# A vision-transformer block on eight cores: three groups of experts, a split weight transfer, an earlier gate and an earlier turn of the class row

## The chip, the cores and the metric

The kernel runs on the 8 cores of one Trainium2 chip; each core takes 4 of 32 images and all of the weights, and the cores don't talk to each other. A core has TensorE (PE) for matrix products, VectorE (DVE), ScalarE (ACT) and GpSimd (POOL) for the rest, and SyncE (SP), which here only issues DMAs; the engines run their own instruction streams in order and wait for each other by semaphores. The metric is the device time in microseconds of the slowest core.

## What is computed

```python
h = patches(x) @ W_proj.T + b_proj                 # 64 patches of each image, 192 wide
h = concat([cls_tok, h])                           # one class token ahead of the 64
h = h + attention(layernorm(h))                    # 12 heads of 64, causal, softmax, W_O, b_O
n = layernorm(h)
s = sigmoid(n @ gate_weight.T)                     # 8 experts in 4 groups of 2
# of s + gate_bias: the best 2 groups, of these the best 2 experts; cw = their s, divided by their sum
y = sum over e of cw[e] * (silu(n @ w1[e].T) * (n @ w3[e].T)) @ w2[e].T
z = (silu(n @ sw1.T) * (n @ sw3.T)) @ sw2.T        # a shared expert for every token
h = h + y + z
```

All experts are computed for all tokens, and the weights `cw` (zero for most) are applied at the end. The class token is the same in every image, and the causal mask lets it see only itself, so it is one row for the whole core.

## The kernel before

A core's 256 patch tokens are two tiles of 128 (two images each), `t` = 0 and 1; the class row goes beside them as one more column. Every width of 192 is split over the contraction into a part of 128 rows (functions that end in `_a`) and one of 64 rows (`_d`); float32 products run as two passes each. Everything is written out by hand: each engine has one block of code whose order is the order of its queue, and all waits are written as `wait_ge`.

**Front.** SP (line 184) issues the pixels with the patch weights (`first`, three pieces; `second`, two), then the weights of queries and keys in two blocks, one for each half of the heads: `wqk[:, 0]` (line 191; it ends with the biases of Q, K and V) and `wqk[:, 1]` (line 193, after a wait for pixels), then `wv`, `wo`, the hidden weights `wffn` and the down weights `w2`. TensorE embeds both tiles, turns the normalised tile 0, and runs `queries_and_keys_a(0)` (line 328), which waits for block 0 and for ScalarE's copy `x_a`, and `queries_and_keys_d(0)`.

**Attention's end.** TensorE runs `project(0)`, `attend(1)`, `project(1)`, then `turn_tile(0)` of the second layer norm and the turn of the class row (lines 583 to 586). ScalarE copies the turned tile to `x2_a` once the semaphore `x2_turned` is at 3; VectorE copies `x2_d`.

**Feed-forward.** The hidden layers of the 9 experts (0 is the shared one) are eight entries of the list `FFN`, line 159: entry 0 is experts 0 to 2 for tile 0 and the class column, entry 1 the same experts for tile 1, and entries 2 to 7 are one expert each (3 to 8) for all 257 columns. `hidden_a(n)` fills two PSUM banks (with w1 and w3), `hidden_d(n)` adds the other 64 rows and signals `f_done`; ScalarE applies silu, and VectorE's `product(n)` multiplies and signals `f_prod`. Entry n from 4 on reuses banks, so its a passes wait for `f_prod` at n - 3, and entry 3 takes the gate's bank, after `gate_exp`.

The gate of tile 0, tile 1 and the class row (`gate_a(g)`, `gate_d(g)` with g = 0, 1, 2; line 476) goes to one bank; `gate_d(1)` signals `gate_done`, ScalarE takes the exponential (line 715) and loads the table for silu, and VectorE computes the routing in 16 small steps (`route`, line 817), with `product(0)` after the 8th and `product(1)` after the 15th; the weights are in `g_w`. For the class gate (g = 2) GpSimd first copies the class column over 128 columns (`cxb`, lines 272 to 275).

**Down.** TensorE's `down(c, t)` makes one product for each expert and tile; VectorE adds each to `y_out`, weighted (`add_down`, line 862). For the class row GpSimd multiplies and adds the down weights itself (line 278), in three shares of three experts:

```python
for c0, prod in ((0, 1), (3, 5), (6, 8)):
    c1 = c0 + 3
    pool.wait_ge(f_prod, prod)
```

It then signals `ysum_done`; TensorE sums over the partitions with a product by ones (`class_down`, line 529). In TensorE's order `class_down` stands ahead of the last expert's two `down`; in VectorE's, the class row's addition (line 923) stands ahead of the last two `add_down`; SP stores the class row first.

Of the kernel before, what the change touches and what calls it, by code (L numbers as in the profile page):

```python
# [12 lines left out]
P = 128  # L13
# [4 lines left out]
SUM_EPS = 1e-06  # L18


def vit_tower(nc, first, second, rows, rows_b, w_qk, w_v, w_o, w_ffn, w_2, out):

# [4 lines left out]
    DR = D - P  # L29
# [3 lines left out]
    NR = NE - 1  # L33
# [7 lines left out]
    HF = HH * P  # L41
# [5 lines left out]
    with ExitStack() as ctx:  # L47
        def sb(name, shape, dt=F32):
            return ctx.enter_context(nc.sbuf_tensor(name, shape, dt))

        def sem(name):
            return ctx.enter_context(nc.semaphore(name))
# [4 lines left out]
        def bank(n):  # L57
            return pair[n // 2][:, n % 2, :]
# [12 lines left out]
        wqk = sb("wqk", [P, 2, 3 * HF + 24])  # L71
# [7 lines left out]
        gate_w = wqk[:, 1, 3 * HF:3 * HF + 2 * NR].rearrange("p (a e) -> p a e", e=NR)  # L79
# [6 lines left out]
        xn1, xn2 = (sb(n, [P, NT, 2 * P]) for n in ("xn1", "xn2"))  # L86
# [11 lines left out]
        x2_a, x2_d = (sb(n, [P, TC]) for n in ("x2_a", "x2_d"))  # L98
# [15 lines left out]
        cxb = sb("cxb", [P, 2, P])  # L114
# [13 lines left out]
        d_pix0 = [sem(f"d_pix0_{n}") for n in range(3)]  # L128
        d_pix1 = [sem(f"d_pix1_{n}") for n in range(2)]
        d_qk = [sem(f"d_qk{n}") for n in range(2)]  # L130
        d_ffn = [sem(f"d_ffn{n}") for n in range(3)]
        d_brow, cst_zero, brow_zero, cst_set, cvrow_kept, cv_turned = (sem(n) for n in (
            "d_brow", "cst_zero", "brow_zero", "cst_set", "cvrow_kept", "cv_turned"))
# [11 lines left out]
        s_done, s_max, s_shifted, s_exp, s_sum, p_done, p_turned, pt_kept = (sem(n) for n in (  # L145
            "s_done", "s_max", "s_shifted", "s_exp", "s_sum", "p_done", "p_turned", "pt_kept"))
        z_done, z_act, z_dve, wo_done, xn2_done, x2_turned, x2_act, x2_dve, cxb_done = (sem(n) for n in (
            "z_done", "z_act", "z_dve", "wo_done", "xn2_done", "x2_turned", "x2_act", "x2_dve", "cxb_done"))
# [21 lines left out]
        def tile_columns(t):  # L170
            return slice(0, P) if t == 0 else slice(P + 1, TC)
# [12 lines left out]
        @block.sync  # L184
        def _(sp):
            for n in range(3):
                sp.dma_start(pix0[:, 2 * n:2 * n + 2, :], first[n]).then_inc(d_pix0[n], 16)
            for n in range(2):
                sp.dma_start(pix1[:, 3 * n:3 * n + 3, :], second[n]).then_inc(d_pix1[n], 16)

            sp.dma_start(wqk[:, 0, :], w_qk[0]).then_inc(d_qk[0], 16)
            sp.wait_ge(d_pix0[1], 16)
            sp.dma_start(wqk[:, 1, :], w_qk[1]).then_inc(d_qk[1], 16)
            sp.wait_ge(d_pix0[2], 16)
            sp.dma_start(wv[:], w_v).then_inc(d_v, 16)
            sp.wait_ge(d_pix1[0], 16)
            sp.dma_start(wo[:], w_o).then_inc(d_o, 16)
            sp.wait_ge(d_pix1[1], 16)
            for n in range(3):
                sp.dma_start(wffn[:, n, :], w_ffn[n]).then_inc(d_ffn[n], 16)  # L200
            sp.dma_start(w2[:], w_2).then_inc(d_w2, 16)

            sp.wait_ge(yc_kept, 1)
            sp.dma_start(out[0:IMG, :], c_out[:]).then_inc(stored, 16)
            sp.wait_ge(y_added, NT * NE - 1)
            sp.dma_start(out[IMG:IMG + P, :], y_out[:, 0, :]).then_inc(stored, 16)
            sp.wait_ge(y_added, NT * NE)
            sp.dma_start(out[IMG + P:IMG + 2 * P, :], y_out[:, 1, :]).then_inc(stored, 16)
            sp.wait_ge(stored, 48)

        @block.gpsimd
        def _(pool):
# [27 lines left out]
            nc.gpsimd.tensor_copy(mask_b[:], mask[:]).then_inc(consts, 1)  # L240
            inverse_deviation(mv1[:, 0, 1:2], ln1[0], 3)
            inverse_deviation(mv1[:, 1, 1:2], ln1[1], 3)
            pool.wait_ge(d_qk[0], 16)
            nc.gpsimd.tensor_copy(k[:, :, :, NQ], bk.unsqueeze(2).to_broadcast([P, HP, IMG])).then_inc(kcls_set, 1)
            nc.gpsimd.memset(g_best[:, :, NR:NR + 1], SUM_EPS)
            step(nc.gpsimd.memset(least[:], 0.0))
# [52 lines left out]
        def _(pe):  # L299
# [23 lines left out]
            def turn_tile(t, xn, normal, first_bank, done):  # L323
                for part in range(2):
                    pe.wait_ge(normal, 2 * t + part + 1)
                    turn(bank(first_bank + part)[:, 0:P], xn[:, t, part * P:(part + 1) * P]).then_inc(done, 1)
# [22 lines left out]
            def queries_and_keys_d(n):  # L349
                t, half = UNITS[n]  # L350
                b = 4 + 2 * (n % 2)
                pe.wait_ge(x1_act, 2 * t + 2)
                for j in range(HH):
                    c = slice(2 * HF + j * P, 2 * HF + (j + 1) * P)
                    pe.matmul(bank(b)[:, j * P:(j + 1) * P], wqk[0:DR, half, c], x_d[:, t, :],  # L355
                              start=False, stop=True, skip_group_check=True)
                    mm = pe.matmul(bank(b + 1)[:, j * P:(j + 1) * P], wqk[DR:P, half, c], xs_d[DR:P, t, :],  # L357
                                   start=False, stop=True, skip_group_check=True)
                mm.then_inc(qk_done, 1)
# [96 lines left out]
            def project(t):  # L456
                pe.wait_ge(z_act, t + 1)
                pe.wait_ge(z_dve, t + 1)
                if t == 0:
                    pe.wait_ge(d_o, 16)  # L460
                else:
                    pe.wait_ge(cout_kept, NT)
                for j in range(HP):
                    if t == 1 and j == HH:
                        pe.wait_ge(z_act, 3)
                        pe.wait_ge(z_dve, 3)
                    mm = pe.matmul(bank(2 + t)[:, 0:D], z[:, j, t, :], wo[:, j, :], start=(j == 0), stop=(j == HP - 1))  # L467
                mm.then_inc(wo_done, 1)
# [12 lines left out]
                          skip_group_check=True)  # L481

            def gate_d(g):
                d = x2_d[0:DR, tile_columns(g)] if g < 2 else cxb[0:DR, 1, :]
                mm = pe.matmul(bank(2)[:, g * NR:(g + 1) * NR], d, gate_w[0:DR, 1, :], start=False, stop=True,
                               skip_group_check=True)
                if g == 1:
                    mm.then_inc(gate_done, 1)

            def hidden_a(n):  # L490
                c0, count, x0, width, b = FFN[n]
                if n in (2, 3, 4, 5, 6, 7):

                    if n == 3:
                        pe.wait_ge(gate_exp, 1)
                    elif n >= 4:
                        pe.wait_ge(f_prod, n - 3)
                for i in range(count):
                    g, e = divmod(c0 + i, EG)
                    pe.wait_ge(d_ffn[g], 16)  # L500
                    for m in range(2):
                        w = (2 * e + m) * P
                        pe.matmul(bank(b + m)[:, i * width:(i + 1) * width], wffn[:, g, w:w + P],  # L503
                                  x2_a[:, x0:x0 + width], start=(i == 0), stop=False, skip_group_check=True)

            def hidden_d(n):
                c0, count, x0, width, b = FFN[n]
                for i in range(count):
                    g, e = divmod(c0 + i, EG)
                    for m in range(2):  # L510
                        rows = slice(m * DR, (m + 1) * DR)
                        w = (2 * EG + e) * P
                        mm = pe.matmul(bank(b + m)[:, i * width:(i + 1) * width], wffn[rows, g, w:w + P],  # L513
                                       x2_d[rows, x0:x0 + width], start=False, stop=True, skip_group_check=True)
                mm.then_inc(f_done, 1)
# [27 lines left out]
            for part in range(2):  # L543
                mm = pe.transpose(bank(7)[:, part * IMG:(part + 1) * IMG], c_xn1[:, part * P:(part + 1) * P],
                                  ident[0:IMG, 0:IMG])
# [32 lines left out]
            turn_p(3)  # L578
            project(0)
            attend(1)  # L580
            project(1)
            turn_tile(0, xn2, xn2_done, 0, x2_turned)
            pe.wait_ge(c_step, 11)
            for part in range(2):
                pe.transpose(bank(part)[:, P:P + IMG], c_xn2[:, part * P:(part + 1) * P], ident[0:IMG, 0:IMG]
                             ).then_inc(x2_turned, 1)
            pe.wait_ge(x2_act, 1)
            hidden_a(0)
            gate_a(0)
# [5 lines left out]
            hidden_d(0)  # L595
            pe.wait_ge(x2_act, 2)
            gate_a(1)
            hidden_a(1)
            pe.wait_ge(x2_dve, 2)
            gate_d(1)  # L600
            hidden_d(1)
            for n in (2, 3, 4):
                hidden_a(n)
            for n in (2, 3, 4):
                hidden_d(n)
            for n in (5, 6, 7):
                hidden_a(n)
            for n in (5, 6, 7):
                hidden_d(n)
            for c in range(NE):  # L610
                if c == NE - 1:
# [393 lines left out]
```

## Time and profile before

| | |
|---|---|
| median of 3 runs | 65.81 us (65.39 to 65.88) |
| the profiled execution | 65.45 us, span 63.7 us from the first to the last instruction (core 1, the slowest) |
| spans of the eight cores | 62.5 to 63.7 us |
| TensorE busy | 58.9 us, 93% of the span |
| VectorE busy | 34.6 us, 54% |
| ScalarE busy | 21.3 us, 34% |
| GpSimd busy | 23.2 us, 36% |
| read from HBM | 6.42 MB |

The span does not hold what lies before the first and after the last instruction, 1.75 us here. A busy TensorE is not one at its peak. In the rows below a time comes first, in us from the span's start, then how long the instructions took together, engine, line, operation, what is written and read, and how many were merged; the bracket at the end is idle time of that engine just before, and what ended it. PE is a matrix product, PEld the load of its stationary operand, and "q" behind an engine is its issuing side.

### The profile page before, as it was taken

What the parts mean: (1) busy time and instruction counts of PE and PEld (TensorE: products, weight loads), DVE (VectorE), ACT (ScalarE), POOL (GpSimd) and SP (SyncE); (2) the same over time, 40 slices, a digit from 0 to 9 for tenths busy, and PEclk for the clock granted to TensorE, in tenths of its full rate; (3) what the DMA queues carried; (4) which work ended last, traced back from release to release, by engine and by line L of the source; (5) the groups of instructions that cost most, each with busy time, mean ns of one, the idle gap of its engine ahead of it and who ended that gap; (6) DMA issues with size and microseconds to landing.
All of it is one profiled execution on the core that took longest, in us unless ns stands there. A gap on an engine that the chain in (4) does not pass through costs nothing.

```text
span 63.7 us, 1488 instructions; the slowest of 8 cores (62.5 to 63.7 us)
## 1 busy us (share of the span) xinstructions
PE 58.9 (93%) x573; PEld 46.5 (73%) x573; DVE 34.6 (54%) x111; ACT 21.3 (34%) x61; POOL 23.2 (36%) x54
## 2 busy tenths in 40 slices
PE   5999999799999999999999798999999999999920
PEld 1359667699879897564698796899867787899900
DVE  0044104854165568589765937310598900999950
ACT  0700002226595495839390401010860702400000
POOL 5437003060001999940003031500001599988200
PEclk9999999999999999999999999999999999999999
DMA  0597999999999852000000000000000000000003
GB/s 0 168 258 196 267 295 285 301 342 321 336 364 305 320 213 80 4 0 5 10 0 0 5 0 0 0 10 0 0 0 0 0 0 0 0 5 0 0 20 106
DMA packets 2187, 6.71 MB, mean 105 GB/s; under 512 B 250, under 2 KB 772, under 8 KB 2180
## 3 DMA queue, kind: packets, MB, share of 16 engines
q1 hardware_dynamic: 2168, 6.61, 33.4%
q8 instruction: 4, 0.07, 0.4%
q14 instruction: 3, 0.02, 0.1%
q10 hardware_dynamic: 12, 0.00, 0.0%
HBM read 6.42 MB, written 0.20 MB: 104 GB/s over the span
## 4 chain that ended last, share of the span: by engine, by line
PE 61%; DMA 13%; DVE 10%; issue 6%; SPq 3%; ACT 2%; DVEq 1%
DMA pix<-second 13%; PE pair L503 11%; PE pair L467 7%; PE pair L355 5%; PE pair L338 5%; PE pair L513 5%; PE pair L366 4%; PE pair L346 4%; DVE y_out L871 4%; PE pair L321 4%; DVE hid L857 3%; PE pair L373 3%; PE pair L450 2%; PE pair L421 2%; PE pair L308 2%
## 5 line engine op out<-in xcount | busy, mean ns | idle before, releaser
L503 PE MATMUL pair<-x_a,wffn 128*128 128x257 f32 (+2 forms) x48 | 9.2, 338 | 0.4 <-ACT x_a L711 0.3
L503 PEld LDWEIGHTS pair<-x_a,wffn 128*128 128x128 f32 x48 | 7.1, 190 | 1.8 <-DVE hid L857 0.8
L526 PE MATMUL pair<-w,hid 128*128 128x192 f32 x36 | 6.3, 329 | 0.0
L222 POOL TENSOR_TENSOR mv<-mv,power 128x1 f32<-128x1 f32 x4 | 2.2, 550 | 10.8 <-DVE mv L747 10.8
L526 PEld LDWEIGHTS pair<-w,hid 128*128 128x128 f32 x36 | 5.8, 190 | 0.3 <-issue 0.3
L302 PE MATMUL pair<-const-bfloat16-1.0 128*128 128x512 bf16 x13 | 5.0, 551 | 0.8 <-PEq L994 0.8
L308 PEld LDWEIGHTS pair<-pix 128*128 128x128 f32 x24 | 4.5, 213 | 1.6 <-DMA pix<-first 1.1
L308 PE MATMUL pair<-pix 128*128 128x192 f32 x24 | 5.3, 363 | 0.1
L513 PE MATMUL pair<-x_d,wffn 64*128 64x257 f32 (+2 forms) x48 | 5.4, 344 | 0.0
L871 DVE SCALAR_TENSOR_TENSOR y_out<-pair,g_w,y_out 128x192 f32<-128x192 f32 x16 | 5.4, 408 | 0.0
L857 DVE TENSOR_TENSOR hid<-pair,silu 128x257 f32<-128x257 f32 (+2 forms) x8 | 3.5, 454 | 3.1 <-ACT silu L672 3.0
L636 ACT ACTIVATE q<-pair,wqk 128x128 f32<-128x128 f32 x12 | 3.5, 365 | 4.6 <-PE pair L357 4.6
L672 ACT ACTIVATE silu<-pair 128x257 f32<-128x257 f32 (+2 forms) x8 | 3.2, 406 | 5.3 <-PE pair L513 5.1
L513 PEld LDWEIGHTS pair<-x_d,wffn 64*128 64x128 f32 x48 | 4.0, 186 | 0.9 <-issue 0.7
L467 PE MATMUL pair<-wo,z 128*128 128x192 f32 x24 | 4.3, 329 | 0.4 <-ACT z L663 0.4
L467 PEld LDWEIGHTS pair<-wo,z 128*128 128x128 f32 x24 | 3.8, 190 | 0.5 <-ACT z L663 0.5
L338 PE MATMUL pair<-x_a,wqk 128*128 128x128 f32 x24 | 3.6, 286 | 0.3 <-ACT x_a L620 0.3
L222 POOL TENSOR_TENSOR c_mv<-c_mv,power 4x1 f32<-4x1 f32 x2 | 1.1, 540 | 7.8 <-DVE c_mv L731 7.8
L355 PE MATMUL pair<-x_d,wqk 64*128 64x128 f32 x24 | 3.7, 289 | 0.0
L357 PE MATMUL pair<-xs_d,wqk 64*128 64x128 f32 x24 | 3.7, 289 | 0.0
L302 PEld LDWEIGHTS pair<-const-bfloat16-1.0 128*128 128x128 bf16 x13 | 1.5, 126 | 3.0 <-issue 2.7
L770 DVE TENSOR_REDUCE smax<-pair 128x6 f32<-128x390 f32 x4 | 2.2, 561 | 2.5 <-PE pair L421 2.5
(140 smaller groups left out, 109.9 us busy)
## 6 DMA issues: line engine op xcount, KB each, us to landing
wffn<-w_ffn SPq DMA_DIRECT2D x3, 576.0 KB, 11.7
wqk<-w_qk SPq DMA_DIRECT2D x2, 588.0 KB, 8.5
pix<-first SPq DMA_DIRECT2D x3, 320.0 KB, 5.3
w<-w SPq DMA_DIRECT2D x1, 864.0 KB, 14.0
wv<-w_v SPq DMA_DIRECT2D x1, 576.0 KB, 8.6
wo<-w_o SPq DMA_DIRECT2D x1, 576.0 KB, 9.6
pix<-second SPq DMA_DIRECT2D x2, 192.0 KB, 7.5
out<-y_out SPq DMA_DIRECT2D x2, 96.0 KB
```

The lines of the kernel that those rows point to most:

```text
L302: pe.matmul(dst[:, 0:columns], warm, nc.const_aps.tensor(1.0, [P, columns], BF16), start=True, stop=True)
L308: mm = pe.matmul(bank(t)[:, 0:D], x, pix0[:, c, 0:D], start=(t == 0 and c == 0), stop=(c == KC - 1))
L338: pe.matmul(bank(b)[:, j * P:(j + 1) * P], wqk[:, half, j * P:(j + 1) * P], x_a[:, t, :], start=(j == 0), stop=False, skip_group_check=True)
L355: pe.matmul(bank(b)[:, j * P:(j + 1) * P], wqk[0:DR, half, c], x_d[:, t, :], start=False, stop=True, skip_group_check=True)
L357: mm = pe.matmul(bank(b + 1)[:, j * P:(j + 1) * P], wqk[DR:P, half, c], xs_d[DR:P, t, :], start=False, stop=True, skip_group_check=True)
L467: mm = pe.matmul(bank(2 + t)[:, 0:D], z[:, j, t, :], wo[:, j, :], start=(j == 0), stop=(j == HP - 1))
L503: pe.matmul(bank(b + m)[:, i * width:(i + 1) * width], wffn[:, g, w:w + P], x2_a[:, x0:x0 + width], start=(i == 0), stop=False, skip_group ...
L513: mm = pe.matmul(bank(b + m)[:, i * width:(i + 1) * width], wffn[rows, g, w:w + P], x2_d[rows, x0:x0 + width], start=False, stop=True, ski ...
L526: mm = pe.matmul(down_bank(c, t)[:, 0:D], hid[:, c, tile_columns(t)], w2[:, c, :], start=True, stop=True)
L636: ins = nc.scalar.activation(q[:, jj, t * P:(t + 1) * P], bank(4 + 2 * (n % 2))[:, j * P:(j + 1) * P], ACT.Identity, bias=bq[:, jj:jj + 1])
L857: nc.vector.tensor_tensor(hid[:, c0:c0 + count, x0:x0 + width], bank(b + 1)[:, 0:count * width].rearrange("p (e c) -> p e c", c=width), si ...
L871: ins = nc.vector.scalar_tensor_tensor(out=y_out[:, t, :], in0=src, scalar=g_w[:, t, c - 1:c], in1=y_out[:, t, :], op0=ALU.mult, op1=ALU.add)
```

## The change

Five edits in four places. The block `wqk[:, 0]` comes as two tensors in two transfers: the columns that the 128-row passes read, and the rest (64-row part and biases), with a semaphore `d_qk0_d` of its own, for which `queries_and_keys_d(0)` and GpSimd's copy of the key bias wait. The class row is turned after `attend(1)`, ahead of `project(1)`, with a wait for `pt_kept`, since its columns lie in banks that held probabilities. Tile 1's `gate_d(1)` follows its `gate_a(1)` directly, and uses 128 rows (the gate's weights are zero in the other 64). The hidden layers of entries 1 to 7 run in the groups 1 to 3 and 4 to 7, in place of 1, 2 to 4 and 5 to 7, so that with entry 0 there are three groups in place of four. GpSimd's class sum and VectorE's order are as before.

```diff
-            sp.dma_start(wqk[:, 0, :], w_qk[0]).then_inc(d_qk[0], 16)
+            sp.dma_start(wqk[:, 0, 0:2 * HF], w_qk0_a).then_inc(d_qk[0], 16)
+            sp.dma_start(wqk[:, 0, 2 * HF:], w_qk0_d).then_inc(d_qk0_d, 16)
             sp.wait_ge(d_pix0[1], 16)
-            sp.dma_start(wqk[:, 1, :], w_qk[1]).then_inc(d_qk[1], 16)
+            sp.dma_start(wqk[:, 1, :], w_qk1).then_inc(d_qk[1], 16)
...
-            pool.wait_ge(d_qk[0], 16)
+            pool.wait_ge(d_qk0_d, 16)
             nc.gpsimd.tensor_copy(k[:, :, :, NQ], bk.unsqueeze(2).to_broadcast([P, HP, IMG])).then_inc(kcls_set, 1)
...
                 b = 4 + 2 * (n % 2)
+                if n == 0:
+                    pe.wait_ge(d_qk0_d, 16)
                 pe.wait_ge(x1_act, 2 * t + 2)
...
             def gate_d(g):
-                d = x2_d[0:DR, tile_columns(g)] if g < 2 else cxb[0:DR, 1, :]
-                mm = pe.matmul(bank(2)[:, g * NR:(g + 1) * NR], d, gate_w[0:DR, 1, :], start=False, stop=True,
+
+                rows = P if g == 1 else DR
+                d = x2_d[0:rows, tile_columns(g)] if g < 2 else cxb[0:rows, 1, :]
+                mm = pe.matmul(bank(2)[:, g * NR:(g + 1) * NR], d, gate_w[0:rows, 1, :], start=False, stop=True,
                                skip_group_check=True)
...
             attend(1)
-            project(1)
-            turn_tile(0, xn2, xn2_done, 0, x2_turned)
+            pe.wait_ge(pt_kept, 4)
             pe.wait_ge(c_step, 11)
             for part in range(2):
                 pe.transpose(bank(part)[:, P:P + IMG], c_xn2[:, part * P:(part + 1) * P], ident[0:IMG, 0:IMG]
                              ).then_inc(x2_turned, 1)
+            project(1)
+            turn_tile(0, xn2, xn2_done, 0, x2_turned)
             pe.wait_ge(x2_act, 1)
...
             gate_a(1)
-            hidden_a(1)
             pe.wait_ge(x2_dve, 2)
             gate_d(1)
-            hidden_d(1)
-            for n in (2, 3, 4):
+            for n in (1, 2, 3):
                 hidden_a(n)
-            for n in (2, 3, 4):
+            for n in (1, 2, 3):
                 hidden_d(n)
-            for n in (5, 6, 7):
+            for n in (4, 5, 6, 7):
                 hidden_a(n)
-            for n in (5, 6, 7):
+            for n in (4, 5, 6, 7):
                 hidden_d(n)
```

In the program this is TensorE's order at the end of the attention, before (`pt,v` is `attend(1)`, `wo,z` is `project(1)`, `ident,xn` the turn of tile 0, `ident,c_xn` that of the class row, `x_a,wffn` entry 0's a passes):

```order
L450 MATMUL pair<-pt,v 64x64 x24
L467 MATMUL pair<-wo,z 128x192 x6
L321 MATMUL pair<-ident,xn 128x128 x2
L585 MATMUL pair<-ident,c_xn 128x4 x2
L503 MATMUL pair<-x_a,wffn 128x129 x6
```

And of the change, at the same place:

```order
L454 MATMUL pair<-pt,v 64x64 x24
L590 MATMUL pair<-ident,c_xn 128x4 x2
L471 MATMUL pair<-wo,z 128x192 x6
L323 MATMUL pair<-ident,xn 128x128 x2
L509 MATMUL pair<-x_a,wffn 128x129 x6
```

The two turns of the class row have moved from behind tile 0's turn to ahead of the projection.

This is TensorE's order from tile 1's gate to the down projections, before (`wqk,x_a` and `wqk,x_d` are the gate's two halves; `x_a,wffn` and `x_d,wffn` the hidden layers' a and d, in 128 columns for entry 1 and 257 for entries 2 to 7, two products to each of these):

```order
L480 MATMUL pair<-wqk,x_a 128x8
L503 MATMUL pair<-x_a,wffn 128x128 x6
L485 MATMUL pair<-wqk,x_d 128x8
L513 MATMUL pair<-x_d,wffn 128x128 x6
L503 MATMUL pair<-x_a,wffn 128x257 x6
L513 MATMUL pair<-x_d,wffn 128x257 x6
L503 MATMUL pair<-x_a,wffn 128x257 x6
L513 MATMUL pair<-x_d,wffn 128x257 x6
L526 MATMUL pair<-w,hid 128x192 x16
L532 MATMUL pair<-ysum,ones 128x192
L526 MATMUL pair<-w,hid 128x192 x2
```

And of the change:

```order
L484 MATMUL pair<-wqk,x_a 128x8
L491 MATMUL pair<-wqk,x_d 128x8
L509 MATMUL pair<-x_a,wffn 128x128 x6
L509 MATMUL pair<-x_a,wffn 128x257 x4
L519 MATMUL pair<-x_d,wffn 128x128 x6
L519 MATMUL pair<-x_d,wffn 128x257 x4
L509 MATMUL pair<-x_a,wffn 128x257 x8
L519 MATMUL pair<-x_d,wffn 128x257 x8
L532 MATMUL pair<-w,hid 128x192 x16
L538 MATMUL pair<-ysum,ones 128x192
L532 MATMUL pair<-w,hid 128x192 x2
```

The gate's second half is ahead of entry 1; entry 4's d passes, which stood third in the last phase but one, stand first in the last phase. The class sum (`ysum,ones`) is where it was.

## Rows read from the trace of the kernel before

**Rows 1.** The page: GpSimd's busy time, and the granted clock in 40 slices.

```profile
PE 58.9 (93%) x573; PEld 46.5 (73%) x573; DVE 34.6 (54%) x111; ACT 21.3 (34%) x61; POOL 23.2 (36%) x54
...
PEclk9999999999999999999999999999999999999999
```

**Rows 2.** Timeline of TensorE, feed-forward stage; start, duration, engine, line, operation.

```profile
42.89 1.58 PE L503 MATMUL pair<-x_a,wffn 128*128 128x128 f32 x12
...
44.40 0.27 PE L485 MATMUL pair<-wqk,x_d 64*128 64x8 f32 x1
...
45.49 3.20 PE L503 MATMUL pair<-x_a,wffn 128*128 128x257 f32 x12
...
47.55 0.73 PEld L503 LDWEIGHTS pair<-x_a,wffn 128*128 128x128 f32 x4 [0.47 <-DVE hid L857]
...
50.12 2.87 PE L503 MATMUL pair<-x_a,wffn 128*128 128x257 f32 x12
...
52.91 1.57 PE L513 MATMUL pair<-x_d,wffn 64*128 64x257 f32 x12
...
54.41 5.47 PE L526 MATMUL pair<-w,hid 128*128 128x192 f32 x32
```

**Rows 3.** The same timeline: ScalarE's exponential for the gate, VectorE's last three products.

```profile
44.83 0.19 ACT L715 ACTIVATE g_t<-pair 128x24 f32<-128x24 f32 x1 [3.22 <-PE pair L485]
...
54.08 1.30 DVE L857 TENSOR_TENSOR hid<-pair,silu 128x257 f32<-128x257 f32 x3 [3.00 <-ACT silu L672]
```

**Rows 4.** The same timeline: GpSimd's second and third share of the class sum.

```profile
51.52 0.19 POOL L286 TENSOR_TENSOR hidc<-hid,g_w 128x3 f32<-128x3 f32 x1
51.78 1.15 POOL L287 TENSOR_TENSOR ysum<-w,hidc 128x576 f32<-128x576 f32 x1
...
55.86 0.20 POOL L286 TENSOR_TENSOR hidc<-hid,g_w 128x3 f32<-128x3 f32 x1
56.13 1.15 POOL L287 TENSOR_TENSOR ysum<-w,hidc 128x576 f32<-128x576 f32 x1
...
58.70 0.59 POOL L296 TENSOR_TENSOR ysum<-ysum 128x192 f32<-128x192 f32 x1
```

**Rows 5.** The same timeline: the class sum on TensorE, the class row on VectorE.

```profile
59.56 0.35 PEld L532 LDWEIGHTS pair<-ysum,ones 128*128 128x128 f32 x2
...
60.37 0.34 DVE L923 TENSOR_TENSOR c_out<-pair,c_h 4x192 f32<-4x192 f32 x1
```

**Rows 6.** The timeline from the class row's norm to the class gate.

```profile
34.83 0.30 DVE L737 TENSOR_SCALAR c_xn<-c_h,c_mv 4x64 f32<-4x64 f32 x1
...
36.11 1.92 PEld L467 LDWEIGHTS pair<-wo,z 128*128 128x128 f32 x12 [0.46 <-ACT z L663]
...
38.48 0.28 PE L585 MATMUL pair<-ident,c_xn 4*128 4x4 f32 x2
...
40.34 0.36 POOL L275 COPY cxb<-x_d 128x128 f32<-128x128 f32 x1
...
40.74 0.39 PE L480 MATMUL pair<-wqk,cxb 128*128 128x8 f32 x2
```

**Rows 7.** The timeline at the query and key weights; last, their time to landing.

```profile
3.06 0.43 SPq L191 DMA_DIRECT2D wqk<-w_qk  x1
...
6.50 0.33 SPq L193 DMA_DIRECT2D wqk<-w_qk  x1
...
12.01 0.27 ACT L620 COPY x_a<-pair 128x128 f32<-128x128 f32 x1 [1.72 <-PE pair L321]
...
12.39 0.74 PEld L338 LDWEIGHTS pair<-x_a,wqk 128*128 128x128 f32 x6 [0.51 <-DMA wqk<-w_qk]
...
13.93 0.18 PEld L355 LDWEIGHTS pair<-x_d,wqk 64*128 64x128 f32 x1
...
14.97 0.75 PEld L338 LDWEIGHTS pair<-x_a,wqk 128*128 128x128 f32 x6
...
DMA to landing us min/median/max: 7.9/8.5/9.2
```

More of the change, by code:

```diff
@@ L18, with vit_tower @@
 SUM_EPS = 1e-06
-def vit_tower(nc, first, second, rows, rows_b, w_qk, w_v, w_o, w_ffn, w_2, out):
+def vit_tower(nc, first, second, rows, rows_b, w_qk0_a, w_qk0_d, w_qk1, w_v, w_o, w_ffn, w_2, out):
     D = out.shape[1]
@@ L130, in vit_tower @@
         d_qk = [sem(f"d_qk{n}") for n in range(2)]
+        d_qk0_d = sem("d_qk0_d")
         d_ffn = [sem(f"d_ffn{n}") for n in range(3)]
@@ L979 @@
                            np.broadcast_to(np.asarray(L0_ffn_gate_bias), (128, 8))], 1)
+    qk0 = np.concatenate([both(w_q[:, :half], w_k[:, :half]), b_heads], 1)
     arrays = {
@@ L984 @@
         "rows_b": np.stack([np.asarray(L0_tok_b_proj), np.asarray(L0_attn_b_O)]),
-        "w_qk": np.stack([np.concatenate([both(w_q[:, :half], w_k[:, :half]), b_heads], 1),
-                          np.concatenate([both(w_q[:, half:], w_k[:, half:]), gate], 1)]),
+        "w_qk0_a": qk0[:, :2 * half],
+        "w_qk0_d": qk0[:, 2 * half:],
+        "w_qk1": np.concatenate([both(w_q[:, half:], w_k[:, half:]), gate], 1),
         "w_v": both(w_v[:, :half], w_v[:, half:]),
```

## The prediction

> **What bounds the kernel now.** I read the page first. TensorE is busy nearly all the time and GpSimd about a third of it [rows 1], which would make GpSimd a bystander. So I read the chain of work that ended last, and then the stage in which the change does most, the feed-forward stage after 42.6 us, row by row on all five engines. There are two chains to see in it.
>
> The first is the visible one. TensorE runs the hidden-layer passes in phases, 128-row passes (I call them a) and then 64-row passes (d): a and d of entry 1, a of entries 2 to 4, d of 2 to 4, a of 5 to 7, d of 5 to 7, and at 54.41 the down projections [rows 2]. One stall lies in it: the 12 a passes at 45.49 take 3.20 us, the 12 at 50.12 take 2.87, and the four from 47.55 wait for a product of VectorE [rows 2]. So 0.33 us is lost. VectorE had product 0 late because it sits inside the routing, which starts only after ScalarE's exponential at 44.83 [rows 3], and this needs tile 1's gate, which is queued behind entry 1's a passes (gate at 44.40, passes from 42.89 [rows 2]).
>
> The second chain is hidden. GpSimd sums the class token's down projection in three shares. The second (experts of entries 2, 3, 4) needs product 4, the third product 7. From the second share's first row at 51.52 to the last addition's end, 58.70 + 0.59 = 59.29, GpSimd works for 7.77 us without a wait; it goes from share to share at 55.86 because it is the late one, not product 7 [rows 4]. TensorE loads the class sum at 59.56 [rows 5]. A signal from one engine to the next takes about 0.05 us, so this chain has only 0.2 us to spare. Behind that load stand TensorE's last two down projections, VectorE's class addition at 60.37 and its last two additions, and all three stores.
>
> **The change part by part.** *Tile 1's gate at once.* Its d half moves from 44.40 to behind its a half, 42.89: 1.51 us earlier [rows 2]. It now uses all 128 rows, but is the same two passes. Exponential, table load and routing move with it; product 0, done in time to release TensorE at 47.55, comes about 46.0, and nothing needs it before 48.4. The 0.33 us stall goes: the last d pass ends at 54.41 - 0.33 = 54.08. The routing weights come earlier too, so GpSimd finishes its first share earlier; that buys nothing, since the second waits for something else, as follows.
>
> *Three groups.* The passes are the same ones; their order is now a of 1, 2, 3, d of 1, 2, 3, a of 4 to 7, d of 4 to 7. Entry 4's d passes, which were in the last d phase but one, are now in the last. I count back from 54.08. Twelve d passes took 1.50 us (52.91 to 54.41) and twelve a passes 2.79 (50.12 to 52.91) [rows 2], so 16 d passes take 2.00 and 16 a passes 3.72: the last d phase begins at 52.08, the a phase ahead of it at 48.36. Does a product hold this a phase up? A finished entry needs about 1.1 us for its silu and product (entry 5 done at 52.91 + 0.50, product at 54.08 + 0.43 [rows 2, 3]). Entry 1's d passes end at 47.36, so products 1, 2, 3 are there near 48.5, 49.0 and 49.5; the passes that wait for them start at 49.3, 50.2 and 51.2. No new stall there.
>
> Product 4 is what is late. From the start of a d phase to the end of its first product it took 54.08 + 0.43 - 52.91 = 1.60 us [rows 2, 3]; after: 52.08 + 1.60 = 53.68. GpSimd's second share, which started at 51.52, can start at 53.73. Nothing else in its 7.77 us changes: the third share's product 7 is done near 55.2, long before GpSimd comes to it at 58.1. So the class sum is there at 61.50 and TensorE can load it at 61.55 in place of 59.56: **+1.99 us**. TensorE, at its down rate, would be ready for it at 59.2 and sits idle 2.3 us, with the two last down projections, the class addition, two additions and the stores behind it as before. The 0.33 us won on TensorE is already in this number; all of the rest of the win waits at the same place.
>
> Could GpSimd be slower or faster in its new place, beside VectorE's additions? The same product over three experts took 1.15 us at 51.78, when VectorE was idle, and 1.15 at 56.13, when it was busy [rows 4]. So 7.77 stands.
>
> *Class row turned earlier.* It leaves the place behind tile 0's turn, 0.28 us at 38.48, ahead of ScalarE's copy, and goes ahead of the output projection of tile 1, where the weight load waits 0.46 us for z [rows 6]. The class row is ready at 34.83 + 0.30 = 35.13, before the attention's end near 35.5; so the hole hides it; without the hole it would cost its 0.28. Entry 0 can start up to 0.28 earlier. But the next step on TensorE, the class gate at 40.74, waits for GpSimd's broadcast, which ends at 40.34 + 0.36 = 40.70 [rows 6] and hangs on the layer norm of tile 1, which starts from the end of the projection, unchanged. So the gain ends there. Bounds 0 to 0.28, taken as 0, to which those rows are nearest.
>
> *First block in two transfers.* SP issues one more, some 0.43 us; it waits from 3.06 + 0.43 to 6.50 before its next issue, so this is hidden [rows 7]. The first part holds what the a passes of queries and keys read. Now the whole block lands 9.2 us after 3.06, at 12.26, and ScalarE's copy of x is done at 12.01 + 0.27 = 12.28; the load starts at 12.39 [rows 7]. So an earlier landing wins at most some 0.05, since the copy comes no earlier. The second part is needed at 13.93, by the added wait on TensorE, behind which the whole attention is queued; it may land 1.6 us after 12.28 without being noticed. GpSimd waits for it too, with only small work on constants and the first class sum, at 20 us, behind. The way to lose is in the queue: if a second transfer holds it for as long as its issue holds SP, 0.43 us, the second block, landing 7.9 us after 6.50, at 14.4, comes at 14.83, and its load is at 14.97 [rows 7]. So the bounds are -0.05 and, on a core without that slack, +0.43; I take 0, since core 1's rows have the slack. The Trainium skill (DMA: Bandwidth & Descriptors, Bandwidth, a table measured from GpSimd's queue) speaks against the split: smaller transfers run at a lower rate, 138 GB/s for 64 KB. By that rate, an estimate, the 204 KB part takes 1.5 us and lands at 13.8, just in time, so the sum would be the same with its margin gone; no row here shows that rate for it.
>
> **Sum.** The profiled execution took 65.45 us (span 63.7). With +1.99 it is 67.44. The median of the runs shown, 65.81, lies 0.36 above the profiled one: 67.8.
>
> **The rivals.** *Class sum stays hidden.* If the end hung on TensorE and VectorE alone, the stall's 0.33 would come out: 65.81 - 0.33 = 65.5, within 1%, with the class turn's 0.28 passed on as well 65.2. For it: spans on GpSimd are called rough by the page. Against it: its steps follow each other by semaphores, so the 7.77 from first to last is bound at both ends. It decides only if those 7.77 us shrink by 2.2 us, to about 5.5 (53.73 to 59.25). Chance 0.06.
>
> *The clock falls while TensorE waits.* It idles 2.3 us ahead of the class sum. The granted clock stayed full through every hole of this trace [rows 1], but none after the start-up was longer than half a microsecond. Six passes come after the wait (two for the class, four down); one took 5.47/32 = 0.17 us [rows 2], and half clock doubles that: +1.0, so 68.8. The Trainium skill (TensorE: Matmul & The Clock Gate, Part 1) states the rule behind this rival, that an idle TensorE is set back from 2.4 to 1.2 GHz. No row shows it in this kernel. Chance 0.07.
>
> *The front gets late.* The split delays the second block past its need, and the whole chain moves by the 0.43 bound: 68.2. Chance 0.04.
>
> **How the numbers follow.** The forecast, the class sum later by 1.7 to 2.4 us, has 0.83. Its low end takes 0.28 of the class turn as passed on, its high end 0.43 of a late block; with the runs' own spread, 65.39 to 65.88, that is 67.1 to 68.3. To hold 8 in 10 with some of the rivals above it, the range goes to 68.5. A difference of 1% is about what a measurement of this kernel can tell from no change; the low rival gives within 1% (0.04) or, with every gain passed on, about the edge of faster (0.02); slower takes the rest, 0.94.
>
> **What would show it.** Right: GpSimd's second share starts near 53.7 after a wait of some 3.5 us for VectorE's product; TensorE idles about 2 us before the class sum's load near 61.5, and VectorE about as long before the class addition; the stall inside the a passes is gone and the first down projection is near 54.1; the class gate still stands near 40.7 though entry 0 starts earlier; the first block's load still follows ScalarE's copy. Wrong: GpSimd's last addition ends before TensorE asks for it, or product 4 comes by 51.5; a stall in the last a phase, which would add to the loss; clock below full at the end, or a wait on the second part of the first block.

## The result and the profile after

The change makes the kernel slower: 67.75 us median of 4 runs (67.62 to 67.85) against 65.84 (65.39 to 65.89), a ratio of 1.030 with a 95% interval of 1.026 to 1.035. The forecast was 67.8, in a range of 67.1 to 68.5. The profiled execution took 67.72 us (+2.27 on that of before); its slowest core is 6, where core 1 was before, and core 6 runs through the front 0.14 us earlier than core 1 did (tile 1's gate is loaded at 42.50 against 42.64), which is to be added when the two timelines are compared. A few executions were disturbed and slower, up to 74.5 us; the ratios leave them out, the medians of the experiments do not.

From the page of the kernel after, the span and the granted clock in 40 slices, which was full to the end before [rows 1]:

```profile
span 65.9 us, 1491 instructions; the slowest of 8 cores (64.2 to 65.9 us)
...
PEclk9999999999999999999999999999999999999555
```

The start of tile 1's gate on TensorE, in the kernel before:

```profile
42.64 0.30 PEld L480 LDWEIGHTS pair<-wqk,x_a 128*128 128x128 f32 x2
42.65 0.39 PE L480 MATMUL pair<-wqk,x_a 128*128 128x8 f32 x2
```

After, the timeline of core 6, in the rows that answer to [rows 6], then [rows 2 to 4]:

```profile
38.65 1.60 PE L509 MATMUL pair<-x_a,wffn 128*128 128x129 f32 x12 [0.25 <-ACT x_a L716]
...
40.60 0.30 PEld L484 LDWEIGHTS pair<-wqk,cxb 128*128 128x128 f32 x2 [0.31 <-POOL cxb L277]
...
42.50 0.39 PE L484 MATMUL pair<-wqk,x_a 128*128 128x8 f32 x2
...
42.97 3.32 PE L509 MATMUL pair<-x_a,wffn 128*128 128x128 f32 x20
...
47.95 3.73 PE L509 MATMUL pair<-x_a,wffn 128*128 128x257 f32 x16
...
51.62 2.00 PE L519 MATMUL pair<-x_d,wffn 64*128 64x257 f32 x16
...
52.79 1.73 DVE L862 TENSOR_TENSOR hid<-pair,silu 128x257 f32<-128x257 f32 x4 [3.62 <-ACT silu L677]
53.36 0.20 POOL L288 TENSOR_TENSOR hidc<-hid,g_w 128x3 f32<-128x3 f32 x1 [3.48 <-DVE hid L862]
53.55 5.47 PE L532 MATMUL pair<-w,hid 128*128 128x192 f32 x32
...
60.53 0.59 POOL L298 TENSOR_TENSOR ysum<-ysum 128x192 f32<-128x192 f32 x1
61.17 0.48 PEld L538 LDWEIGHTS pair<-ysum,ones 128*128 128x128 f32 x2 [2.45 <-POOL ysum L298]
...
61.96 1.49 PE L532 MATMUL pair<-w,hid 128*128 128x192 f32 x4
62.20 0.34 DVE L928 TENSOR_TENSOR c_out<-pair,c_h 4x192 f32<-4x192 f32 x1 [2.61 <-PE pair L538]
```

GpSimd sits idle for 3.48 us until VectorE has product 4, starts its second share at 53.36, and has the class sum at 60.53 + 0.59 = 61.12: 7.76 us of work, as before [rows 4]. TensorE waits 2.45 us for it, VectorE 2.61 (2.20 on core 7, shown below, where the two passes that make the class row's sum ran at full clock). The stall inside the a passes is gone, and the first down projection is at 53.55. The chain of work that ended last now runs over GpSimd, 12% of the span; none of it did before:

```profile
53.25 0.02 POOLq L283
53.27 0.09 issue
53.36 0.20 POOL hidc L288
...
59.87 0.59 POOL ysum L297
60.46 0.04 issue
60.50 0.64 POOLq L47
61.13 0.04 issue
61.18 0.99 PE pair L538 x2
```

One thing is beside that. On core 6 the last four down passes take 1.49 us, 0.81 before. Core 7, on the same die, loads the class sum 0.03 us earlier, and this is its timeline:

```profile
61.14 0.30 PEld L538 LDWEIGHTS pair<-ysum,ones 128*128 128x128 f32 x2 [2.44 <-POOL ysum L298]
...
61.57 0.81 PE L532 MATMUL pair<-w,hid 128*128 128x192 f32 x4
```

The granted clock of core 6, by stretch (PE, PEld, DVE, ACT and POOL busy time, then PEclk, DMA share and GB/s), fell from 2.4 GHz to half, 1.2 GHz, about when its wait ended:

```profile
60.00:61.00 1.00, 0.00 (x0) 0.00 (x0) 0.00 (x0) 0.00 (x0) 0.92 (x2) 1.00 0.00 0
61.00:61.60 0.60, 0.42 (x1) 0.43 (x2) 0.00 (x0) 0.00 (x0) 0.12 (x1) 0.69 0.00 0
61.60:62.50 0.90, 0.90 (x4) 0.90 (x4) 0.30 (x1) 0.00 (x0) 0.00 (x0) 0.50 0.00 0
```

On core 7 it stayed full through the last pass, which ended at 62.38, and fell only behind it:

```profile
61.60:62.50 0.90, 0.79 (x5) 0.49 (x4) 0.73 (x3) 0.00 (x0) 0.00 (x0) 1.00 0.00 0
...
63.50:65.00 1.50, 0.00 (x0) 0.00 (x0) 0.00 (x0) 0.00 (x0) 0.00 (x0) 0.72 0.34 112
```

Core 6's span is 65.9 us, core 7's 65.1: the clock costs 0.8 us there. In each of the four runs the slowest core was one whose mean clock was 0.962 to 0.964 (cores 6, 5, 2 and 1).

### The profile page after: what moved, and what is told of

Same layout as the page of the kernel before. It is cut to its first block, busy times and chain, and to the rows that moved or that the text cites. A ratio compares the mean times of both kernels' runs of the same rounds, so it can differ in the third digit from the quotient of the medians.

```text
span 65.9 us, 1491 instructions; the slowest of 8 cores (64.2 to 65.9 us)
## 1 busy us (share of the span) xinstructions
PE 59.7 (91%) x573; PEld 47.9 (73%) x573; DVE 35.1 (53%) x111; ACT 21.4 (32%) x61; POOL 23.3 (35%) x54
## 4 chain that ended last, share of the span: by engine, by line
PE 77%; POOL 12%; DVE 3%; issue 2%; ACT 1%; POOLq 1%
PE pair L509 10%; PE pair L304 8%; PE pair L310 7%; PE pair L471 6%; PE pair L359 5%; PE pair L340 5%; PE pair L519 5%; PE pair L370 4%; PE pair L348 4%; PE pair L323 4%; POOL ysum L289 4%; PE pair L454 3%; PE pair L377 3%; POOL ysum L292 2%; PE pair L425 2%
## 5 line engine op out<-in xcount | busy, mean ns | idle before, releaser
L509 PE MATMUL pair<-x_a,wffn 128*128 128x257 f32 (+2 forms) x48 | 8.7, 334 | 0.2 <-ACT x_a L716 0.2
L532 PE MATMUL pair<-w,hid 128*128 128x192 f32 x36 | 7.0, 351 | 0.0
L532 PEld LDWEIGHTS pair<-w,hid 128*128 128x128 f32 x36 | 6.5, 206 | 0.3 <-issue 0.3
L224 POOL TENSOR_TENSOR mv<-mv,power 128x1 f32<-128x1 f32 x4 | 2.2, 552 | 11.4 <-DVE mv L752 11.4
L519 PE MATMUL pair<-x_d,wffn 64*128 64x257 f32 (+2 forms) x48 | 4.9, 339 | 0.0
```

Source lines behind the costliest of these rows:

```text
L532: mm = pe.matmul(down_bank(c, t)[:, 0:D], hid[:, c, tile_columns(t)], w2[:, c, :], start=True, stop=True)
```

## The experiments

Each kernel was timed beside the kernel before on the same chip; the ratio is to that, with its 95% interval.

**The groups put back**, all else as in the change:

```diff
-            for n in (1, 2, 3):
+            hidden_a(1)
+            hidden_d(1)
+            for n in (2, 3, 4):
                 hidden_a(n)
...
-            for n in (4, 5, 6, 7):
+            for n in (5, 6, 7):
                 hidden_a(n)
```

> The change with the hidden layers' groups put back (entry 1 alone, 2 to 4, 5 to 7); the split transfer, the early turn and the early gate stay. Theory (the class sum on GpSimd waits for product 4, which only the grouping made late): GpSimd's second share starts right behind its first, near 50 us, and the class sum is ready near 57.8, before TensorE asks for it, so nothing of the 1.9 us loss is left and the stall's 0.33 is won: about 65.5 us, between 65.2 and 65.9. Rival (the split transfer, the turn or the gate carries the loss): 67 us or more.

Measured: 65.48 us median, ratio 0.991 (0.987 to 0.994). With the split, the turn and the gate still in, the loss is gone. Its timeline:

```profile
51.76 0.19 POOL L288 TENSOR_TENSOR hidc<-hid,g_w 128x3 f32<-128x3 f32 x1 [1.00 <-DVE hid L864]
...
54.95 5.17 PEld L532 LDWEIGHTS pair<-w,hid 128*128 128x128 f32 x32 [0.33 <-issue]
...
60.10 0.35 PEld L538 LDWEIGHTS pair<-ysum,ones 128*128 128x128 f32 x2
```

The second share starts 3.2 us ahead of the first down projection (only 0.2 us ahead in the change), and the load at 60.10 waits for nothing. Two expected details were off: the share does not follow straight on the first, it waits 1.00 us for product 4; and the class sum is there at 59.83 and not near 57.8 (0.9 us of this is a later front on this core), only 0.27 us ahead of the load.

**The groups alone**, on the kernel before:

```diff
             gate_d(1)
-            hidden_d(1)
-            for n in (2, 3, 4):
+            for n in (2, 3):
                 hidden_a(n)
-            for n in (2, 3, 4):
+            for n in (1, 2, 3):
                 hidden_d(n)
...
-            for n in (5, 6, 7):
+            for n in (4, 5, 6, 7):
                 hidden_a(n)
```

> The kernel before with the new groups alone (1 to 3, 4 to 7); gate, turn and transfer as before. Theory (the grouping alone is the loss): product 4 near 53.7 to 54, GpSimd's second share starts there, TensorE idles about 2 us before the class sum; product 1, which waits behind a later routing, also holds up entry 5's passes by some 0.7 us. 67.9 to 68.7 us. Rival (the loss needs the other edits): 65.5 to 66.2 us.

Measured: 68.97 us median, ratio 1.043 (1.037 to 1.049), even slower than the change, and a little above what was expected.

```profile
50.36 2.46 PEld L503 LDWEIGHTS pair<-x_a,wffn 128*128 128x128 f32 x12 [0.78 <-DVE hid L856]
...
54.90 0.19 POOL L286 TENSOR_TENSOR hidc<-hid,g_w 128x3 f32<-128x3 f32 x1 [3.00 <-DVE hid L856]
...
62.70 0.30 PEld L532 LDWEIGHTS pair<-ysum,ones 128*128 128x128 f32 x2 [2.43 <-POOL ysum L296]
```

The grouping alone brings GpSimd's wait for a product (3.00 us) and TensorE's for the sum (2.43). Without the earlier gate, entry 5's passes also wait 0.78 us for product 1, which stands behind the 15th step of a later routing; with it, the change's 16 a passes at 47.95 have no such wait. So the early gate is what keeps the new groups free of this stall.

**TensorE kept busy during the wait**, on the change. Nine products into a free bank:

```diff
             def class_down():
-                pe.wait_ge(ysum_done, 1)
                 pe.wait_ge(y_added, NT * 5 + 1)
+                keep_warm(9, bank(0))
+                pe.wait_ge(ysum_done, 1)
```

> The change with nine bfloat16 products of 512 columns into a free bank ahead of the class sum, while TensorE waits for GpSimd (some 2.0 of its 2.4 idle us). They change no result. Theory (of the 1.9 us, a part is the granted clock, which fell to half on the slowest core during the wait and made the last six passes some 0.9 to 1.0 us longer): the clock stays at 1.0 until TensorE's last pass on every core, and the time falls to that of the slowest core without it, 0.4 to 0.7 us less than 67.75: 67.0 to 67.4. Rival (the fall of the clock lies behind the work that counts): the same 67.75 within 0.2.

Measured: 67.32 us median, ratio 1.020 (1.016 to 1.023), against 1.030 (1.026 to 1.035) without them. The slowest core of its profile, 5, in its timeline; its last passes run at full clock:

```profile
59.19 2.13 PE L304 MATMUL pair<-const-bfloat16-1.0 128*128 128x512 bf16 x9
...
61.50 0.30 PEld L539 LDWEIGHTS pair<-ysum,ones 128*128 128x128 f32 x2 [0.67 <-POOL ysum L298]
...
61.93 0.81 PE L532 MATMUL pair<-w,hid 128*128 128x192 f32 x4
```

The class sum comes no earlier, but the last passes keep their 0.81 us; every core's mean clock in the profile is 0.992 or more. About a third of the loss, 0.011 of 0.030 in the ratio or some 0.7 us, was the clock, and two thirds the wait itself. The Trainium skill (TensorE: Matmul & The Clock Gate, Part 1) says that an idle TensorE is set back to half clock. The 0.50 on core 6 agrees; core 7, after a wait of the same 2.4 us, still had 1.00 in its last passes.

**Other shares for GpSimd's class sum**, on the change: experts 3 and 4 after product 3, expert 5 after product 4, 6 to 8 after product 7, all additions kept.

```diff
-            for c0, prod in ((0, 1), (3, 5), (6, 8)):
-                c1 = c0 + 3
+            for c0, c1, prod in ((0, 3, 1), (3, 5, 4), (5, 6, 5), (6, 9, 8)):
...
-                    step(nc.gpsimd.tensor_tensor(ysum[:, 0:3], ysum[:, 0:3], ysum[:, 3:6], ALU.add))
+                    step(nc.gpsimd.tensor_tensor(ysum[:, 0:2], ysum[:, 0:2], ysum[:, 3:5], ALU.add))
...
+                elif c0 == 5:
+                    step(nc.gpsimd.tensor_tensor(ysum[:, 0], ysum[:, 0], ysum[:, 5], ALU.add))
```

> The change with GpSimd's class sum cut into other shares (experts 0 to 2 after product 0; 3 and 4 after product 3; 5 after product 4; 6 to 8 after product 7), all additions kept. Theory (the whole loss is GpSimd's chain behind product 4): only about 4 us of GpSimd's work is left behind product 7, near 54.5, so the class sum is ready near 58.4, before TensorE comes to it near 59.0; the clock stays full, and the change's gains on TensorE (0.72 us from the gate to the first down projection) come through: 65.1 us, between 64.8 and 65.4, faster than both kernels. Rival (something else in the change holds the end): 66.5 us or more.

Measured: 65.01 us median, ratio 0.985 (0.981 to 0.990): 1.5% faster than the kernel before, and faster than the change.

```profile
54.05 5.17 PEld L533 LDWEIGHTS pair<-w,hid 128*128 128x128 f32 x32 [0.33 <-issue]
...
58.58 0.59 POOL L299 TENSOR_TENSOR ysum<-ysum 128x192 f32<-128x192 f32 x1
59.22 0.33 PEld L539 LDWEIGHTS pair<-ysum,ones 128*128 128x128 f32 x2
```

The sum is there at 59.17, some 0.7 us later than expected, and just in time: the load at 59.22 follows the first down projection by 5.17 us, and by 5.15 before (59.56 - 54.41 [rows 2, 5]).

**One part alone** on the kernel before, three kernels. The class row's turn moved:

```diff
             attend(1)
-            project(1)
-            turn_tile(0, xn2, xn2_done, 0, x2_turned)
+            pe.wait_ge(pt_kept, 4)
             pe.wait_ge(c_step, 11)
...
+            project(1)
+            turn_tile(0, xn2, xn2_done, 0, x2_turned)
```

> The kernel before with the class row's turn alone moved ahead of the projection of tile 1. Theory (the hole hides the turn, and what it gives entry 0 is lost again at the class gate, which waits for GpSimd's broadcast): entry 0's passes start 0.2 to 0.4 us earlier after the projection's end, the class gate stands behind a new idle time of TensorE of about 0.3 us, and the time is the same within 0.2%. Rival (the gain goes through): 0.28 us, 0.4%, faster.

Measured: ratio 1.002 (0.998 to 1.006), no difference, and not the 0.4% gain of the rival. The projection's start, entry 0's start and class gate:

```profile
36.48 2.19 PE L467 MATMUL pair<-wo,z 128*128 128x192 f32 x12
...
39.13 1.41 PEld L503 LDWEIGHTS pair<-x_a,wffn 128*128 128x128 f32 x12 [0.49 <-ACT x_a L712]
...
41.08 0.30 PEld L480 LDWEIGHTS pair<-wqk,cxb 128*128 128x128 f32 x2 [0.31 <-POOL cxb L275]
```

From the projection's start, entry 0 comes 2.65 us later, where it was 2.92 before (39.06 - 36.14), and the class gate 4.60, as before (40.74 - 36.14). The gain is turned into a wait of 0.31 us.

Tile 1's gate moved, with the 128 rows of the change (not shown):

```diff
+            pe.wait_ge(x2_dve, 2)
+            gate_d(1)
             hidden_a(1)
-            pe.wait_ge(x2_dve, 2)
-            gate_d(1)
             hidden_d(1)
```

> The kernel before with tile 1's gate alone moved ahead of entry 1's passes (groups, turn and transfer as before). Theory (the gate's only gain is the 0.33 us stall before entry 4's passes): no stall there, product 0 some 1.5 us earlier, first down projection 0.3 to 0.4 us earlier after the gate, time 0.3 to 0.4 us, 0.5%, less. GpSimd's second share then starts as soon as its first is done. Rival (the end hangs on GpSimd or VectorE, and the stall is worth nothing): the same within 0.1%.

Measured: 65.66 us median, ratio 0.996 (0.993 to 0.998), so 0.28 us less. The stall is gone (the 12 a passes take 2.87 us, as the later ones did), and gate to first down projection takes 54.68 - 43.23 = 11.45 us, 11.76 before (54.41 [rows 2] - 42.65).

```profile
43.23 0.39 PE L480 MATMUL pair<-wqk,x_a 128*128 128x8 f32 x2
...
46.08 2.87 PE L505 MATMUL pair<-x_a,wffn 128*128 128x257 f32 x12
...
54.68 5.17 PEld L528 LDWEIGHTS pair<-w,hid 128*128 128x128 f32 x32 [0.33 <-issue]
```

The first block in two transfers, with the waits and tensors that go with it:

```diff
-            sp.dma_start(wqk[:, 0, :], w_qk[0]).then_inc(d_qk[0], 16)
+            sp.dma_start(wqk[:, 0, 0:2 * HF], w_qk0_a).then_inc(d_qk[0], 16)
+            sp.dma_start(wqk[:, 0, 2 * HF:], w_qk0_d).then_inc(d_qk0_d, 16)
```

> The kernel before with the first query and key block in two transfers and nothing else. Theory: its first product still follows ScalarE's copy by 0.1 us, the second part lands before TensorE asks for it on every core, and the time is the same within 0.3%. Rivals: 0.4 us, 0.7%, slower (later blocks pushed back past their need), or 0.1 to 0.3% faster (cores on which the block came after the copy).

Measured: ratio 0.999 (0.996 to 1.002), no difference.

The three ratios multiply to 0.996, while the gate, the turn and the split together, with the groups put back, gave 0.991 (0.987 to 0.994) on another chip. What the rest is, if it is more than the spread, is not shown.

**With the other shares: the groups put back, and the split taken back.** The same kernel as above ran again beside two others, one with the four groups of before, one with the first block in one transfer.

> The change with GpSimd's class sum in the other shares, beside the two others of this call on one chip, as their measure. Theory: 0.985 to 0.989 of the kernel before.

Measured: ratio 0.987 (0.983 to 0.991).

> The change with GpSimd's class sum in the other shares and the groups of entries put back (1, 2 to 4, 5 to 7). Theory (each phase of passes costs TensorE a fixed 0.15 to 0.2 us beside its passes, so that one pair of phases less saved 0.39 us, which the first kernel with the groups back, on the old shares, could not show apart from GpSimd's sum): from tile 1's gate to the first down projection 11.4 us against 11.06 in the new groups, and the time 0.3 to 0.4 us, 0.5%, above that of the same shares with the new groups. Rival (the number of phases is worth nothing once the stall is gone): the same within 0.2%.

Measured: ratio 0.991 (0.988 to 0.994). Gate to first down projection takes 54.36 - 42.91 = 11.45 us in four groups and 54.35 - 43.30 = 11.05 in three. So a pair of phases less is worth 0.40 us on TensorE, and no stall is in either. The four groups:

```profile
42.91 0.30 PEld L485 LDWEIGHTS pair<-wqk,x_a 128*128 128x128 f32 x2
...
54.36 5.17 PEld L533 LDWEIGHTS pair<-w,hid 128*128 128x128 f32 x32 [0.33 <-issue]
```

And the three:

```profile
43.30 0.30 PEld L485 LDWEIGHTS pair<-wqk,x_a 128*128 128x128 f32 x2
...
54.35 5.17 PEld L533 LDWEIGHTS pair<-w,hid 128*128 128x128 f32 x32 [0.33 <-issue]
```

In the time the difference is 0.37%, 0.24 us; the intervals overlap, so the time alone doesn't settle it.

> The change with GpSimd's class sum in the other shares, and the first query and key block in one transfer again. Theory (the split is worth nothing, since ScalarE's copy of x is the last to come): the same ratio to the kernel before as with the split, 0.985, within 0.003. Rival (the split holds back later blocks, or brings the first product forward): a ratio below 0.980, or above 0.990.

Measured: ratio 0.990 (0.986 to 0.993), outside the 0.003 that was expected and just short of the rival's 0.990. The two-transfer kernel's 0.985 was timed on another chip, so the question stayed open; hence the pair on one chip:

> The same shares and new groups with the first block in one transfer, beside the same kernel with two on one chip. Theory (the split is worth nothing): within 0.2% of it. Rival (the split is worth 0.4%, as the earlier ratios 0.9853 and 0.9897 would have it): 0.2 to 0.3 us above it.

Measured: ratio 0.989 (0.986 to 0.992), 0.2% above 0.987: inconclusive in the time. But the trace of its slowest core has one of the cases that the split is for:

```profile
12.47 0.27 ACT L622 COPY x_a<-pair 128x128 f32<-128x128 f32 x1 [1.71 <-PE pair L322]
...
13.03 0.74 PEld L339 LDWEIGHTS pair<-x_a,wqk 128*128 128x128 f32 x6 [0.66 <-DMA wqk<-w_qk]
```

The copy is done at 12.74 and the load comes 0.29 us later, for the transfer; where the transfer was not late, it came 0.11 later (12.28 to 12.39 [rows 7]). Core 1 of the same profile has 0.82, core 6 has 0.52. Over the profiles of the six kernels with one transfer, the one before among them, the load came more than 0.12 us behind the copy on 15 of 48 cores, at most 0.97 (the gate alone, core 5, its slowest); over the seven with two transfers, on 1 of 56 (0.19). So the split does take the late block away, but for that one; that the time gains by it is not shown.

## Why the prediction was right, and where it was not

**The class sum as the new end: right.** Product 4 moved into the last phase, GpSimd's second share waited for it (3.48 us, forecast some 3.5), its 7.77 us stayed 7.76 beside VectorE's additions, and TensorE waited (2.45 us, forecast 2.3) with the last down projections, the class addition and the stores behind it. Putting the groups back takes the loss away, the groups alone bring it, and the other shares take it away with the new groups left in: the loss comes from the grouping, by way of this chain.

**TensorE's gain: mis-sized.** The term was 0.33 us, the stall, with "the passes are the same ones" priced in proportion to their number. The stall was right (0.31 in the kernel with the gate alone). But from the gate to the first down projection the change took 53.55 - 42.50 = 11.05 us and not 11.4. A phase has a fixed part: 12 and 16 a passes took 2.79 and 3.67 us (50.12 to 52.91 [rows 2]; 47.95 to 51.62), which is 0.22 for a pass and 0.15 for the phase; 12 and 16 d passes 1.50 and 1.93, which is 0.11 and 0.21. By these two estimates one pair of phases fewer is 0.36, and the two groupings on the same shares measured 0.40. So the last d phase began at 51.62 + 0.14 for the front, 51.76, where the prediction counted back to 52.08. GpSimd's second share lost 0.09 of this again: it began 1.74 us behind the phase's start, not 1.65, since the step from VectorE's product (done at 53.22) to GpSimd's first row took 0.14 and not 0.05. The class sum was loaded at 61.17 + 0.14 = 61.31, and not 61.55.

**The clock: a rival at 0.07 that came true.** It was priced at +1.0 us and cost 0.8 on the slowest core. It was counted as unlikely, since no hole of the trace before showed it; but no hole there was nearly as long, as the prediction says itself, so its rows spoke neither way. With 8 cores and the slowest one counting, one core is enough.

**The sum: close in part by luck.** Of the span's 2.2 us (65.9 - 63.7), the later load makes 1.75 (61.31 - 59.56, forecast 1.99) and the clock 0.8; the front takes off 0.14, and the end some 0.15, as VectorE, idle by then, adds the class row sooner (0.63 us behind the load on core 7, 0.81 before). The prediction then added 0.36, since the median lay that far above the profiled execution before; here it lay 0.03 above it. So the clock's 0.8, which the sum had at nothing, made up for 0.24, 0.14, 0.15 and 0.33 that came out smaller than forecast. Without it the median would have been near 67.1, by the kernel kept busy 1.020 of the kernel before: the low edge of the range.

**The class row's turn: right.** Entry 0 started earlier, and the gain ended at the class gate behind GpSimd's broadcast. **The split: right for the slowest cores of both profiles**, where the copy was last (load 0.11 us behind it), and no part of the loss that it bounded at 0.43 showed: on core 6 the second part landed at 3.90 + 8.3 = 12.2 us, 0.6 behind the first (3.42 + 8.2), where the prediction's estimate gave 1.5, and it was needed at 13.78. Its gain of "some 0.05" was read from one core and is too small a bound: in other profiles a late block cost the load up to 0.86 us (0.97 for 0.11).

## What to carry to other kernels

When work is regrouped, follow each result to all of its readers, and not only to the engine that is busy: an engine that works a third of the time can hold a serial chain whose slack is 0.2 us. Before a phase is merged, move or cut the chain that reads its early results, as the other shares did here; with them TensorE came to its down projections 0.40 us sooner than in the old groups, though the intervals of the two kernels' times overlap. And where TensorE is made to wait close to the end, count the clock as part of the price of the wait.

## What was not expected of the hardware

Behind the same wait of 2.4 us the last passes ran at a granted clock of 1.00 on core 7 and of 0.50 on core 6, in the same execution; core 7's fell too, but after them. In four executions, a different core was the slow one each time. In this kernel a phase of passes costs TensorE an estimated 0.15 to 0.21 us beside its passes, where it changes between 128-row and 64-row products (12 against 16 passes).
